# Dummy identity products ahead of the score products of three narrow attentions

## The chip, the cores and the metric

The kernel runs on the 8 cores of one Trainium2 chip, one launch, no exchange between cores. Each core takes one sequence of the batch (512 tokens of width 128) through all layers, with its own group of the grouped feed-forward weights. The time is that of the slowest core, in microseconds (us) on the device. Before the change it is 501.69 us (median of 3 runs, 500.92 to 505.46).

## The reference

Eight residual steps follow each other, each on a layer-normed input. Three of them are narrow attentions with 16 heads of only 8 numbers each. One works within patches of 128 tokens:

```python
xp = x.reshape(B * n, P, D)                      # P = 128: patches
scores = jnp.einsum('bhtd,bhTd->bhtT', q, k) / jnp.sqrt(jnp.asarray(D_HEAD, x.dtype))
w = jax.nn.softmax(scores, axis=-1)
out = jnp.einsum('bhtT,bhTd->bhtd', w, v)
```

Two work within sequences: `L1_attn_a` on sequences of 128 and `L1_attn_b` on 256 tokens in the form of their own inputs, but here both are called on x with its 512 tokens, so that each head has 512 x 512 scores. The other steps are a product-key feed-forward (twice), a wide attention with 16 heads of 64 numbers, and a grouped linear feed-forward (twice). All of it is in float32.

## The kernel before

The program is a row of stages: patch attention, feed-forward `ffn0`, wide attention, `ffn1`, sequence attention `attn1`, linear `lin0`, sequence attention `attn2`, linear `lin1`. Every stage ends with a barrier. Each engine has its own instruction list, in the order in which the code writes it, and the engines meet at semaphores. No scheduler moves anything.

The change touches `narrow_attention`, which builds the patch attention (`local=True`) and both sequence attentions (`local=False`). Its heads are 8 wide, so queries and keys are spread over 32 rows a head (three parts of a split precision, and a row for the maximum). Within patches a product of scores uses 32 rows of TensorE's array, within sequences 64. A softmax needs two products of the same scores. The maxima product (L514 within patches, L515 within sequences) has queries on the partitions, and VectorE reduces it to row maxima (L381, L385). TensorE turns these maxima (L558), VectorE copies them out (L392), and a DMA on SyncE's queue (L263) puts them into a row of the queries. Then the product for the exponentials (L521, L522) has the keys on the partitions with the maximum already subtracted, and ScalarE takes the exponential (L330). TensorE weighs the values with the result (L579, L582).

TensorE's list has a lead-in and a loop. The lead-in runs the maxima products of steps 0 to 2 and, between them, products that spread the next queries and keys (L463). The loop runs step by step the maxima product of step n + 3 together with the exponential product of step n, the turn of the maxima of step n + 2, and the weighing of values for earlier heads. Its first two passes also spread the last group. Within patches there are 8 steps of two units (a unit fills one of three PSUM banks with four 128 x 128 scores), within sequences 16 steps of four units (a unit is one 128 x 512 product). A maxima product may start when the bank that it writes has been reduced (`wait_for_max`), an exponential product when its bank has been read and its row of maxima has landed (`wait_for_exp`). `score_pairs` is the step within patches, `score_units` that within sequences.

`keep_clock_up` (L646) already exists. It multiplies the identity by itself, four times side by side, into a bank that is not yet in use: two such products while a stage waits for its normed input, and one after the projections. Nobody reads what it writes.

Of the kernel before, what the change touches and what calls it, by code (L numbers as in the profile page):

```python
# [19 lines left out]
P = 128  # L20
CORES = 8
TILES = 4
# [116 lines left out]
def narrow_attention(nc, stage, x, ident, banks, weights, spread, local, start=None, prefetch=None):  # L139
# [10 lines left out]
    UNITS = 2 if local else TILES  # L150
# [9 lines left out]
    def heads_at(step):  # L160
        return ORDER[2 * step:2 * step + 2] if local else ORDER[step:step + 1]

    def kind_of(head):
        return 0 if local else head % 2
# [21 lines left out]
    def copied(n, group, kind=None):  # L186

        return copies.index((n, group, kinds[n] - 1 if kind is None else kind)) + 1

    ctx = ExitStack()  # L190
    with ctx:
# [18 lines left out]
        ps_max = [s.ps() for j in range(3)]  # L210
# [214 lines left out]
        def _(pe):  # L425
            def tile(t):
                return slice(P * t, P * (t + 1))
# [3 lines left out]
            if out_major:  # L431
# [4 lines left out]
                last.then_inc(w_full, 1)  # L436

            keep_clock_up(pe, ps_max[0], ident, 2)
            wq, wk, wv, wo = ((w if out_major else raw)[:, n, :] for n in range(4))
            for t in range(TILES):  # L440
# [12 lines left out]
            last.then_inc(proj_full["q"], 1)  # L453
            pe.matmul(ps_proj["k"], wk, xnT[:], start=True, stop=True).then_inc(proj_full["k"], 1)
            keep_clock_up(pe, ps_max[0], ident, 1)

            def spread_group(n, group):
# [23 lines left out]
            def operands(step, unit):  # L481
                head = heads_at(step)[unit if local else 0]
                j = head % GROUP
                rows = slice(32 * j, 32 * (j + 1)) if local else slice(64 * (j // 2), 64 * (j // 2 + 1))
                return q_rows[rows, head // GROUP, kind_of(head), :], k_rows[rows, head // GROUP, :]

            def wait_for_max(step, unit):

                index = step * UNITS + unit
                head = heads_at(step)[unit if local else 0]  # L490
                if step == 0:
                    pe.wait_ge(first_q_done, 1)
                    pe.wait_ge(copy_done, copied("k", 0) if local else copied("q", 0))
                elif unit == 0 or local:
                    group = head // GROUP
                    if group:
                        pe.wait_ge(copy_done, copied("q", group, kind_of(head)))
                if index >= 3:
                    pe.wait_ge(max_done, index - 2)

            def wait_for_exp(step, unit):
                if unit == 0:
                    pe.wait_ge(maxrow_in[step % 2], 16 * (step // 2 + 1))
                index = UNITS * step + unit
                if index >= 3:
                    pe.wait_ge(exp_done, index - 2)
                else:
                    pe.wait_ge(copy_done, copied("k" if index else "q", max(index, 1)))

            def scores_for_max(step, unit, t=None):  # L510
                q, k = operands(step, unit)
                bank = ps_max[(UNITS * step + unit) % 3]
                if local:
                    return pe.matmul(bank[:, tile(t)], q[:, tile(t)], k[:, tile(t)], start=True, stop=True)  # L514
                return pe.matmul(bank, q[:, tile(unit)], k, start=True, stop=True)  # L515

            def scores_for_exp(step, unit, t=None):
                q, k = operands(step, unit)
                bank = ps_exp[(UNITS * step + unit) % 3]
                if local:  # L520
                    return pe.matmul(bank[:, tile(t)], k[:, tile(t)], q[:, tile(t)], start=True, stop=True)  # L521
                return pe.matmul(bank, k[:, tile(unit)], q, start=True, stop=True)  # L522

            def score_pairs(max_step, exp_step):

                for unit in range(UNITS):
                    if max_step is not None:
                        wait_for_max(max_step, unit)
                    if exp_step is not None:
                        wait_for_exp(exp_step, unit)  # L530
                for t in range(TILES):
                    for unit in range(UNITS):
                        if max_step is not None:
                            last = scores_for_max(max_step, unit, t)
                            if t == TILES - 1:
                                last.then_inc(max_full, 1)
                        if exp_step is not None:
                            last = scores_for_exp(exp_step, unit, t)
                            if t == TILES - 1:
                                last.then_inc(exp_full, 1)  # L540

            def score_units(max_step, exp_step, units):

                for unit in units:
                    if max_step is not None:
                        wait_for_max(max_step, unit)
                        scores_for_max(max_step, unit).then_inc(max_full, 1)
                    if exp_step is not None:
                        wait_for_exp(exp_step, unit)
                        scores_for_exp(exp_step, unit).then_inc(exp_full, 1)  # L550
# [44 lines left out]
            for step in range(LEAD):  # L595
                if local:
                    score_pairs(step, None)
                    if step:
                        max_transpose(step - 1)
                else:  # L600
                    score_units(step, None, (0, 1))
                    if step:
                        max_transpose(step - 1)
                    score_units(step, None, (2, 3))
                if step == 0:
                    pe.wait_ge(b_done["q"], 1)
                    spread_group("k", 2)
                elif step == 1:
                    pe.wait_ge(copy_done, copied("v", 0))
                    spread_group("q", 2)  # L610
            for step in range(STEPS):
                max_step = step + LEAD if step + LEAD < STEPS else None
# [30 lines left out]
            last.then_inc(misc_full, 1)  # L643

def keep_clock_up(pe, bank, ident, products):  # L646

    for n in range(products):
        pe.matmul(bank, ident[:], ident[:].unsqueeze(1).to_broadcast([P, TILES, P]), start=True, stop=True)  # L650

class Norms:
# [125 lines left out]
def product_key_ffn(nc, stage, x, ident, banks, weights, fold=False, load_later=None):  # L779
# [13 lines left out]
    with ctx:  # L793
# [261 lines left out]
        def _(pe):  # L1055
            if fold:
                weights.turn_on_tensor(pe, sets[0], ident)
            else:
                keep_clock_up(pe, sets[0][0], ident, 2)
# [842 lines left out]
```

## Time and profile before

| | us |
|---|---|
| median of 3 runs | 501.69 |
| profiled execution, its own time | 501.72 |
| span of its slowest core (core 2), first to last instruction | 499.6 |
| spans of the eight cores | 495.5 to 499.6 |
| TensorE busy | 420.1 (84% of the span) |
| VectorE busy | 304.5 (61%) |
| ScalarE busy | 264.6 (53%) |

### The profile page before, as it was taken

The page shows a single profiled execution, that of the slowest core. Times are in us where ns is not written, and L with a number is a line of the kernel's source. Part 1 is how long each engine was busy: PE and PEld are TensorE (multiplying, and loading weights), DVE is VectorE, ACT ScalarE, POOL GpSimd, SP SyncE. Part 2 cuts the span into 40 slices and gives each one's busy share as a digit, 9 for nine tenths or more (in the row PEclk, how much of TensorE's full clock was granted, in tenths as well). Part 3 has the DMA queues.
Part 4 walks back from the last instruction along what each step waited for, and adds up shares of the span by engine and source line. Part 5 has one row for each costly group of instructions (what it writes and reads, how often), then busy time and mean ns, then how long its engine had stood idle before and what let it go on. Part 6 is the DMA issues. An engine that isn't in the chain of part 4 may idle for free. (4 is left out here: it accounts for less than half of the span.)

```text
span 499.6 us, 6475 instructions; the slowest of 8 cores (495.5 to 499.6 us)
## 1 busy us (share of the span) xinstructions
PE 420.1 (84%) x2210; PEld 236.8 (47%) x2210; DVE 304.5 (61%) x710; ACT 264.6 (53%) x490; POOL 131.8 (26%) x111
## 2 busy tenths in 40 slices
PE   6788683894778999999997668899999779999974
PEld 3465531693454555656553248754433365443322
DVE  3551369976685666665035999357994134889703
ACT  2354258541777768773421956055877214477740
POOL 3700065303026446555604732010000021000001
PEclk9855697999799999999998979995999859559998
DMA  3410150000000000000003000000000000000000
GB/s 99 101 18 3 39 130 0 1 1 2 0 0 0 2 0 2 2 0 1 0 1 74 1 1 1 0 0 3 1 3 0 1 0 1 2 1 2 1 2 21
DMA packets 14432, 6.52 MB, mean 13 GB/s; under 512 B 9056, under 2 KB 13792, under 8 KB 14400
## 3 DMA queue, kind: packets, MB, share of 16 engines
q1 hardware_dynamic: 13728, 4.66, 3.9%
q0 software_dynamic: 672, 1.45, 1.5%
q8 instruction: 18, 0.29, 0.2%
q14 instruction: 14, 0.11, 0.1%
HBM read 5.71 MB, written 0.26 MB: 12 GB/s over the span
## 5 line engine op out<-in xcount | busy, mean ns | idle before, releaser
L385 DVE TENSOR_REDUCE attn_rowmax<-banks 128x1 f32<-128x512 f32 x128 | 81.3, 680 | 13.4 <-PE banks L515 12.9
L330 ACT ACTIVATE attn_probs<-banks 128x512 f32<-128x512 f32 x128 | 67.8, 601 | 23.8 <-PE banks L522 23.5
L1532 DVE TENSOR_REDUCE wide_rowmax<-banks 128x1 f32<-128x512 f32 x64 | 43.9, 691 | 31.3 <-PE banks L1632 30.9
L515 PE MATMUL banks<-attn_k_rows,attn_q_rows 64*128 64x512 f32 x128 | 61.6, 563 | 1.1 <-DVE attn_rowmax L385 1.0
L522 PE MATMUL banks<-attn_q_rows,attn_k_rows 64*128 64x512 f32 x128 | 58.5, 533 | 0.9 <-ACT attn_probs L330 0.9
L1465 ACT ACTIVATE wide_probs<-banks 128x512 f32<-128x512 f32 x64 | 36.8, 596 | 31.3 <-PE banks L1661 29.0
L515 PEld LDWEIGHTS banks<-attn_k_rows,attn_q_rows 64*128 64x128 f32 x128 | 25.7, 229 | 34.0 <-issue 22.7
L681 POOL MEMSET lin_power<- 128x4 f32 x2 | 0.2, 102 | 138.3 <-POOLq L50 138.3
L1411 POOL TENSOR_TENSOR wide_part_sums<-wide_probs 128x512 f32<-128x512 f32 x15 | 19.1, 1273 | 65.8 <-ACT wide_probs L1465 65.8
L1675 PE MATMUL banks<-wide_probs,wide_v 128*64 128x512 f32 x128 | 34.2, 616 | 0.0
L582 PE MATMUL banks<-attn_probs,spread_v_one 128*32 128x512 f32 x256 | 33.7, 616 | 0.0
L1090 PE MATMUL banks<-ffn_diag,ffn_gate 128*128 128x128 f32 x256 | 30.1, 276 | 2.6 <-DVE ffn_gate L1009 2.6
L1090 PEld LDWEIGHTS banks<-ffn_diag,ffn_gate 128*128 128x128 f32 x256 | 29.4, 192 | 4.0 <-DVE ffn_gate L1009 3.0
L881 POOL TENSOR_TENSOR ffn_pair<-ffn_sim 128x2048 f32<-128x2048 f32 x8 | 30.1, 3776 | 4.1 <-ACT ffn_sim L912 4.1
L1632 PE MATMUL banks<-wide_k_aa,wide_q_ab 128*128 128x512 f32 x64 | 26.5, 419 | 3.9 <-ACT wide_k_aa L1450 1.5
L1001 DVE SCALAR_TENSOR_TENSOR ffn_gate<-ffn_pair,ffn_best,ffn_gate 128x512 f32<-128x512 f32 x32 | 29.3, 972 | 0.0
L522 PEld LDWEIGHTS banks<-attn_q_rows,attn_k_rows 64*128 64x128 f32 x128 | 24.6, 214 | 8.4 <-issue 5.0
L1660 PE MATMUL banks<-wide_q_ab,wide_k_aa 128*128 128x512 f32 x64 | 26.3, 410 | 0.5 <-ACT wide_probs L1465 0.5
L1661 PE MATMUL banks<-wide_q_am,wide_k_b 65*128 65x512 f32 x64 | 25.3, 396 | 0.0
L1078 PE MATMUL banks<-ffn_xnT,ffn_w_wg 128*128 128x512 f32 x16 | 11.2, 788 | 16.7 <-DVE ffn_mlp_silu L1029 16.7
L650 PE MATMUL banks<-ident 128*128 128x512 f32 x30 | 18.2, 728 | 6.6 <-PEq L50 5.1
L937 ACT ACTIVATE ffn_gate<-ffn_pair,ffn_neg_best 128x512 f32<-128x512 f32 x32 | 20.4, 707 | 0.0
(271 smaller groups left out, 800.8 us busy)
## 6 DMA issues: line engine op xcount, KB each, us to landing
wide_w_q_whole<-in_L_attn_b_kernel_dram SPq DMA_DIRECT2D x1, 512.0 KB, 5.0
wide_w_k_whole<-in_L_attn_b_kernel_dram SPq DMA_DIRECT2D x1, 512.0 KB, 7.4
wide_w_wv<-in_L_attn_b_kernel_dram SPq DMA_DIRECT2D x1, 512.0 KB, 8.3
wide_w_wo<-in_L_attn_b_WO_dram SPq DMA_DIRECT2D x2, 256.0 KB, 5.4
lin_w_w<-in_L_ffn_W_dram SPq DMA_DIRECT2D x2, 256.0 KB, 4.1
attn_q_rows<-attn_maxT SPq DMA_DIRECT2D x32, 2.0 KB
x<-in_L_attn_a_x_dram SPq DMA_DIRECT2D x1, 256.0 KB, 3.2
ffn_w_wq<-in_L_ffn_Wq_dram SPq DMA_DIRECT2D x1, 256.0 KB, 4.4
```

What stands on the lines that cost most here:

```text
L330: act.activation(probs[:, slot, first:first + SEQ], ps_exp[(UNITS * step + unit) % 3], ACT.Exp, scale=D ** -0.5).then_inc(exp_done, 1)
L385: dve.tensor_reduce(rowmax[:, step % 2, u:u + 1], bank, AX.X, ALU.max).then_inc(max_done, 1)
L515: return pe.matmul(bank, q[:, tile(unit)], k, start=True, stop=True)
L522: return pe.matmul(bank, k[:, tile(unit)], q, start=True, stop=True)
L582: last = pe.matmul(pv_banks[group][32 * j:32 * (j + 1), :], lhs, probs[:, slot, SEQ * kt:SEQ * (kt + 1)], start=(kt == 0), stop=(kt == TIL ...
L881: pool.tensor_tensor(pair[:, n], sim[:, n, 0, :, 0:ROWS].unsqueeze(3) .to_broadcast([P, PK_HEADS, ROWS, KEYS]), sim[:, n, 1].unsqueeze(2). ...
L1001: dve.scalar_tensor_tensor(gate[:, b, h, :], pair[:, n, h].rearrange("p a k -> p (a k)"), best[:, n, h, TOP - 1:TOP], gate[:, b, h, :], AL ...
L1090: last = pe.matmul(ps_gate[b][:, P * c:P * (c + 1)], gate[:, b, h, P * c:P * (c + 1)], diag[:, b, h, :], start=(h == 0), stop=(h == PK_HEA ...
L1465: act.activation(probs[:, pair % 2, h, SEQ * kt:SEQ * (kt + 1)], ps_exp[j % 2], ACT.Exp, scale=SCALE)\
L1532: dve.tensor_reduce(rowmax[:, pair % 2, unit:unit + 1], ps_max[unit % 2], AX.X, ALU.max)\
L1632: pe.matmul(ps_max[unit % 2], q_ab[:, pair % SLOTS, h, tile(t)], k_aa[:, pair % SLOTS, h, :], start=True, stop=True).then_inc(max_full, 1)
L1675: last = pe.matmul(ps_pv[D * j:D * (j + 1), :], v[:, kt, D * head:D * (head + 1)], probs[:, pair % 2, j, SEQ * kt:SEQ * (kt + 1)], start=( ...
```

## The change

Two calls of `keep_clock_up` are added, and the function gets a width. An added call issues one product of the identity with two copies of itself: 128 rows, 128 columns of weights, 256 columns out, float32. It is written into the bank that the maxima product behind it fills, after the waits for that bank, and the maxima product overwrites it.

```diff
--- before.py
+++ after.py
@@ -528,6 +528,9 @@
                         wait_for_max(max_step, unit)
                     if exp_step is not None:
                         wait_for_exp(exp_step, unit)
+                if max_step is not None:
+
+                    keep_clock_up(pe, ps_max[(UNITS * max_step) % 3], ident, 1, 2)
                 for t in range(TILES):
                     for unit in range(UNITS):
                         if max_step is not None:
@@ -544,6 +547,9 @@
                 for unit in units:
                     if max_step is not None:
                         wait_for_max(max_step, unit)
+                        if exp_step is None:
+
+                            keep_clock_up(pe, ps_max[(UNITS * max_step + unit) % 3], ident, 1, 2)
                         scores_for_max(max_step, unit).then_inc(max_full, 1)
                     if exp_step is not None:
                         wait_for_exp(exp_step, unit)
@@ -643,11 +649,12 @@
             last.then_inc(misc_full, 1)
 
 
-def keep_clock_up(pe, bank, ident, products):
+def keep_clock_up(pe, bank, ident, products, tiles=TILES):
 
 
     for n in range(products):
-        pe.matmul(bank, ident[:], ident[:].unsqueeze(1).to_broadcast([P, TILES, P]), start=True, stop=True)
+        pe.matmul(bank[:, 0:tiles * P], ident[:], ident[:].unsqueeze(1).to_broadcast([P, tiles, P]),
+                  start=True, stop=True)
```

In the patch attention this makes 8 products: one ahead of each of the three lead-in steps, and one ahead of each of the first five passes of the loop, which are those that still have maxima to compute. In each sequence attention it makes 12: one ahead of each of the 4 maxima products of the 3 lead-in steps. The loops of the sequence attentions, the wide attention and the feed-forwards keep their lists. Lines behind the first call move down by 3 to 6; the identity products, L650 before, are L656.

On TensorE, from the last spreads before the patch attention's lead-in to the first pass of its loop, the list with the change reads as follows (L656 is the identity product, L514 and L521 are score products of patches, L564 turns maxima, L463 spreads).

```order
L463 MATMUL banks<-patch_q_b,spread_matrix 128x512
L656 MATMUL banks<-ident 128x256
L514 MATMUL banks<-patch_k_rows,patch_q_rows 128x128 x8
L463 MATMUL banks<-patch_k_a,spread_matrix 128x512
L463 MATMUL banks<-patch_k_b,spread_matrix 128x512
L656 MATMUL banks<-ident 128x256
L514 MATMUL banks<-patch_k_rows,patch_q_rows 128x128 x8
L564 MATMUL banks<-ident,patch_rowmax 8x128
```

Before the change the two rows of L656 are not there, and the score products follow the spreads directly.

On TensorE, the lead-in of the first sequence attention before the change, from the last spread ahead of it to the turn of the first maxima (L515 is the maxima product, L558 the turn):

```order
L463 MATMUL banks<-attn_q_b,spread_matrix 128x512
L515 MATMUL banks<-attn_k_rows,attn_q_rows 128x512 x4
L463 MATMUL banks<-attn_k_a,spread_matrix 128x512
L463 MATMUL banks<-attn_k_b,spread_matrix 128x512
L515 MATMUL banks<-attn_k_rows,attn_q_rows 128x512 x2
L558 MATMUL banks<-ident,attn_rowmax 4x128
```

And the same place with the change, its first step and half of the second:

```order
L463 MATMUL banks<-attn_q_b,spread_matrix 128x512
L656 MATMUL banks<-ident 128x256
L515 MATMUL banks<-attn_k_rows,attn_q_rows 128x512
L656 MATMUL banks<-ident 128x256
L515 MATMUL banks<-attn_k_rows,attn_q_rows 128x512
L656 MATMUL banks<-ident 128x256
L515 MATMUL banks<-attn_k_rows,attn_q_rows 128x512
L656 MATMUL banks<-ident 128x256
L515 MATMUL banks<-attn_k_rows,attn_q_rows 128x512
L463 MATMUL banks<-attn_k_a,spread_matrix 128x512
L463 MATMUL banks<-attn_k_b,spread_matrix 128x512
L656 MATMUL banks<-ident 128x256
```

Four maxima products in a row have become four pairs of an identity product and a maxima product. Nothing else changed places.

## Rows read from the trace of the kernel before

**Rows 1.** The page's slices, 12.5 us a digit: TensorE busy and its granted clock.
```profile
PE   6788683894778999999997668899999779999974
...
PEclk9855697999799999999998979995999859559998
```
**Rows 2.** Cores: span and mean granted TensorE clock.
```profile
core 1: 498.5 us, clock 0.876
core 2: 499.6 us, clock 0.876
```
**Rows 3.** Stretches, core 2: length, busy of PE, PEld, DVE, ACT, POOL, clock, DMA.
```profile
30.50:35.50 5.00, 5.00 (x68) 3.52 (x66) 3.22 (x7) 2.96 (x6) 0.00 (x0) 0.50 0.02 5
...
42.00:50.00 8.00, 6.66 (x71) 4.47 (x64) 0.55 (x2) 3.36 (x7) 0.00 (x0) 0.50 0.00 1
...
332.40:334.90 2.50, 2.09 (x8) 1.02 (x7) 1.98 (x4) 1.57 (x3) 0.00 (x0) 1.00 0.00 0
334.90:340.90 6.00, 6.00 (x13) 2.73 (x14) 4.88 (x10) 1.95 (x3) 0.00 (x0) 0.51 0.00 0
340.90:352.00 11.10, 11.10 (x36) 5.15 (x35) 9.09 (x17) 8.49 (x16) 0.00 (x0) 0.50 0.01 3
352.20:366.00 13.80, 13.40 (x82) 4.85 (x80) 13.68 (x26) 10.86 (x22) 0.00 (x0) 1.00 0.01 1
...
430.40:447.50 17.10, 17.10 (x58) 7.14 (x56) 14.37 (x27) 12.78 (x23) 0.00 (x0) 0.50 0.00 1
```
**Rows 4.** PE in order of time, patch attention: start, length, instruction, idle before.
```profile
1.54 3.78 PE L650 MATMUL banks<-ident 128*128 128x512 f32 x4 [1.54 <-POOL ident L1799]
...
26.40 0.44 PE L514 MATMUL banks<-patch_k_rows,patch_q_rows 32*128 32x128 f32 x1 [4.20 <-DMA patch_q_rows<-patch_maxT]
...
28.35 0.62 PE L463 MATMUL banks<-patch_k_b,spread_matrix 32*128 32x512 f32 x1
28.46 0.44 PE L514 MATMUL banks<-patch_k_rows,patch_q_rows 32*128 32x128 f32 x1
...
35.53 0.47 PE L514 MATMUL banks<-patch_k_rows,patch_q_rows 32*128 32x128 f32 x1
```
**Rows 5.** PE in order of time, first sequence attention, opening to the loop.
```profile
322.24 1.88 PE L650 MATMUL banks<-ident 128*128 128x512 f32 x4
...
329.85 0.39 PE L463 MATMUL banks<-attn_q_b,spread_matrix 32*128 32x512 f32 x1
330.17 1.16 PE L475 MATMUL banks<-attn_w,attn_xnT 128*128 128x128 f32 x8
...
332.39 0.96 PE L515 MATMUL banks<-attn_k_rows,attn_q_rows 64*128 64x512 f32 x3
...
340.92 0.62 PE L522 MATMUL banks<-attn_q_rows,attn_k_rows 64*128 64x512 f32 x1
```
**Rows 6.** The same of the second sequence attention, first maxima and first exponential product.
```profile
421.56 0.96 PE L515 MATMUL banks<-attn_k_rows,attn_q_rows 64*128 64x512 f32 x3
...
430.37 0.62 PE L522 MATMUL banks<-attn_q_rows,attn_k_rows 64*128 64x512 f32 x1
```
**Rows 7.** DVE in order of time, first sequence attention's lead-in and loop.
```profile
332.92 3.89 DVE L385 TENSOR_REDUCE attn_rowmax<-banks 128x1 f32<-128x512 f32 x6 [1.90 <-PE banks L515]
...
345.63 1.29 DVE L385 TENSOR_REDUCE attn_rowmax<-banks 128x1 f32<-128x512 f32 x2 [1.00 <-PE banks L515]
```
**Rows 8.** Stretches of cores 1, 3 and 7, first sequence attention's lead-in.
```profile
331.00:341.00 10.00, 9.98 (x20) 4.47 (x20) 6.79 (x13) 3.69 (x7) 0.00 (x0) 0.50 0.00 0
...
331.00:341.00 10.00, 9.98 (x22) 4.16 (x20) 7.97 (x15) 2.83 (x6) 0.00 (x0) 0.50 0.00 0
...
328.50:330.80 2.30, 2.30 (x7) 1.48 (x7) 0.13 (x1) 2.30 (x5) 0.00 (x0) 0.70 0.00 0
```
**Rows 9.** PE in order of time on core 1, the same lead-in.
```profile
331.35 2.43 PE L515 MATMUL banks<-attn_k_rows,attn_q_rows 64*128 64x512 f32 x4
...
341.08 0.62 PE L522 MATMUL banks<-attn_q_rows,attn_k_rows 64*128 64x512 f32 x1
```

## The prediction

> **What bounds the kernel now.** The change adds work to TensorE alone, so the question is where TensorE sets the pace and at which clock. I read the page's slices first: TensorE is busy nearly throughout, and the granted clock dips in the slices that hold the patch attention (the third to the fifth) and in some later ones [rows 1]. No barrier runs between cores, and their mean clocks are close [rows 2], so one core can be read for all, and the slowest sets the time. Then I asked for stretches [rows 3]. In the patch loop (30.50 to 35.50) TensorE is busy 5.00 us of 5.00 at clock 0.50, while VectorE has 3.22 and ScalarE 2.96: TensorE at half clock is the bound there. In the lead-in of the first sequence attention the clock is 1.00 at first (332.40 to 334.90) and then falls, and stays at 0.50 over the first passes of the loop (340.90 to 352.00): TensorE 11.10 us of 11.10, VectorE 9.09. Once it is up again (352.20 to 366.00), VectorE is busy 13.68 of 13.80 and sets the pace. So a higher clock is worth the 2.0 us that VectorE idles in that first stretch, and in the second sequence attention 17.10 - 14.37 = 2.7 us [rows 3]. TensorE's order of time [rows 4 to 6, 9] gives the durations, VectorE's [rows 7] what waits.
>
> **Cost of one dummy.** Four instructions of 512 columns, two products, take 3.78 us at half clock [rows 4] and 1.88 us at full clock [rows 5]. An instruction alone ends later than its columns need, so the spacing is what counts: 0.43 us at full clock (three spacings and a last one of 0.59 us make 1.88), and 0.85 at half clock. An added product has half the columns and also two instructions: 0.43 us at full clock, 0.85 at half clock. A change between products of 32 or 64 rows and products of 128 adds about 0.1 us each way: the 32-row product at 329.85 needs about 0.21 us for its columns, and the 128-row one starts 0.32 later [rows 5].
>
> **Patch attention, loop: five dummies.** The loop runs at half clock from its first product on [rows 3, 4]. Would dummies lift it? The nearest row is the stretch 42.00 to 50.00, where score products of 32 rows alternate with value products of 128 rows and turns of 128 x 128: still 0.50 throughout. One dummy in over 3 us is not a denser mix than that, so I take half clock. On the other side of the bound, full clock, see the second rival. In the lists each pass then holds 0.85 + 0.1 = 0.95 us more. Two of the five come behind a spread, and there more is lost: the spread of 28.35 and the score product of 28.46 use different rows and run side by side [rows 4], but a product of all 128 rows has to wait until the spread is out, about 0.5 us later. So 3 x 0.95 + 2 x 1.45 = 5.7 us. TensorE has no idle time between 30.50 and 35.50 to hide that, and VectorE and ScalarE only follow it. The five passes start at 26.40 and the fifth at 35.53, 2.3 us apart; I expect 3.2 to 3.7.
>
> **Patch attention, lead-in: three dummies.** The second and third lie in the shadow of the wait for the first row of maxima, in which TensorE idles 4.20 us [rows 4]: nothing, unless the DMA became faster; without that cover they would cost 0.5 us each. The first delays the maxima that this DMA carries by 0.5 to 0.8 us. Its landing may move by all of that or, if the transfer waits for something else, not at all. I take 0.5. Patch attention: +6.2 us, between 2 (most of it overlapped) and 7.
>
> **Sequence attentions, lead-in: 12 dummies each.** Now the first maxima product starts at 332.39 and the first exponential product at 340.92, 8.5 us [rows 5]; in the second 421.56 to 430.37, 8.8 us [rows 6]. VectorE's reductions come 0.64 us apart or closer (six within 3.89 us) [rows 7], 12 of them and two copies of maxima make about 8. With the change a unit on TensorE is 0.43 (dummy) + 0.1 + 0.21 (512 columns) + 0.1 = 0.84 us at full clock. That is longer than a reduction, so TensorE becomes the bound, and the three banks do not help, as they only let it run ahead. Twelve units are 10.1 us; two spreads of about 0.7 (two products and two changes; four of them before 332.39 are 0.23 to 0.34 apart) and two turns of about 0.25 make 12.0. That is +3.5 and +3.2 us. VectorE has no slack in the loop to catch up.
> Which clock? A lead-in of 128-row products is most like the opening at 322.24 [rows 5], which runs at full clock, so I take full clock wherever the lead-in starts with it, as on core 2 (1.00 in 332.40 to 334.90) [rows 3].
>
> **What comes back.** The clock is then still up when the loop starts. There two passes that spread the last group cost VectorE 1.00 us of waiting at half clock [rows 7], where one of the two is shown. But the loop itself gets no dummies, and its products are those beside which the clock stayed at 0.50 in 340.90 to 352.00 [rows 3]. I expect the clock to fall in the second or third pass: one of the two waits is saved, 1.0 us an attention, between 0 and the 2.0 and 2.7 us named above. -2.0 us in all. Next late after that is TensorE again, in the passes before and when the weighing of values begins.
>
> **Sum.** Against the profiled execution's own 501.72 us (its span is 499.6, and the median of the runs is 501.69, so the same): 501.7 + 6.2 + 6.7 - 2.0 = 512.6 us.
>
> **Rivals.**
> *The lead-in runs cold.* On cores 1, 3 and 7 the clock had fallen just before the first maxima product of the first sequence attention: core 1 and core 3 show 0.50 over the whole of 331.00 to 341.00, core 7 already 0.70 in 328.50 to 330.80 [rows 8]. No dummy stands ahead of that point. There a unit is 0.85 + 0.1 + 0.43 + 0.1 = 1.5 us; twelve are 18, with spreads (1.3) and turns (0.3) 21.2 us, against 9.7 us now (331.35 to 341.08) [rows 9]: +11.5 instead of +3.5 less 1.0. With core 1's span 1.1 us below core 2's, 512.6 + 9.0 - 1.1 = 520.5 us if the clock stays down to the end of the lead-in, about 516 if dummies lift it half way. It decides whether on any core the fall comes before the dummies, and in this execution it did on three. Against it: the place of the fall differs from core to core, and core 2 does not show it. Chance 0.32.
> *The clock stays up everywhere; no slower.* The dummies keep it at 1.00 in both loops and in the patch attention. Sequences: 6.7 - 2.0 - 2.7 = +2.0 us. Patch loop: half of 2.3 us a pass, plus 0.43 + 0.2 for the dummy, is 1.8, 0.5 less a pass, 2.5 in all; behind it TensorE's 6.66 us in 42.00 to 50.00 [rows 3] would halve, of which I keep 2.5, as ScalarE's copies stand in the same chain. 501.7 + 2.0 - 5.0 = 498.7 us. It decides whether one dummy a pass changes the clock. The Trainium skill speaks for it, in "TensorE: Matmul & The Clock Gate", section "Loop structure matters more than you think": whether products stay warm follows from the loop's nest, back-to-back products good, long waits between them bad. The rows here do not bear that out by busy time alone: TensorE is busy 5.00 of 5.00 us in the patch loop and 11.10 of 11.10 in the sequence loop, both at 0.50 [rows 3]; by that rule neither would have been cold to begin with, and the sum would be that of this rival. Chance 0.12.
> *Part of the cost is hidden.* If the lead-ins of the sequences stay at VectorE's pace, as dummy and product overlap more than the 0.84 us a unit, only the patch attention pays, less 1.0 us: 501.7 + 6.2 - 1.0 = 506.9; the same if the patch attention pays 2 and the lead-ins half. For it: VectorE needs about 8 of the 8.5 us already. Against it: identity products follow one another at exactly their columns' time [rows 5]. Chance 0.14.
>
> **The numbers.** My forecast, 512.6 us, has 0.42. Its own range is 508 to 516: patch 2 to 7, refund 0 to 4.7. The range over the cases is 505 to 521: it leaves out the clock that stays up and the worst of the cold lead-ins. One per cent is 5.0 us, about what a measurement of this kernel can tell from no change. Faster by more than that (below 496.7) needs the second rival with all its upper bounds: 0.05. Within it, the rest of that rival and a part of the third: 0.14. Slower (above 506.7): 0.81.
>
> **What would show it.** After the change, the patch loop's passes lie 3.2 to 3.7 us apart at clock 0.50 (under 2.3 at 1.00 if the second rival holds). In the sequences' lead-ins the clock is 1.00, from first dummy to first exponential product 12 us, VectorE waits for L515's successor at 0.84 us a unit, and the clock falls in the loop's second or third pass; a core with 0.50 there shows 21 us instead. Wrong would make me: dummies that overlap with score products, a clock that rises in the patch loop, or a loop that stays at 1.00 without dummies.

## The result, and the profile after

The kernel before took 502.36 us (median of 4 executions, 500.92 to 505.46), the changed kernel 526.51 us (4 executions, 524.50 to 528.04): 1.0466 times as long, 95% interval 1.039 to 1.0543. The ratio counts only executions in which neither die was slowed, so it is not quite that of the two medians. The change is slower, as forecast, but by 24 us and not by 11, and outside the range of 505 to 521. The forecast's cold rival was priced at 520.5.

The cores no longer agree as they did in [rows 2]. The list of cores gives for each its span and mean granted clock:

```profile
core 1: 522.3 us, clock 0.867
core 2: 506.5 us, clock 0.910
...
core 5: 522.6 us, clock 0.873
```

Cores 0, 2, 4 and 6 end at 506 to 509, core 3 at 515.3, and cores 1, 5 and 7 at 521 to 523; the profiled execution's own time is 524.50. In every execution on record at least three cores had spans over 519 us, not always the same ones. So an early core and a late one have to be read side by side. First the granted clock in the page's slices, which are now those of core 5, against [rows 1]:

```profile
PEclk8855697998899999999998699955599988999997
```

The three digits 5 in the clock's second half are the lead-in and the first passes of the first sequence attention. In [rows 1] the same attention shows one such digit.

TensorE in order of time, core 2 (start, length, instruction), first sequence attention. L656 is the dummy, L515 the maxima product, L522 the exponential product:

```profile
337.16 0.70 PE L656 MATMUL banks<-ident 128*128 128x256 f32 x2
337.79 0.49 PE L515 MATMUL banks<-attn_k_rows,attn_q_rows 64*128 64x512 f32 x1
338.21 0.70 PE L656 MATMUL banks<-ident 128*128 128x256 f32 x2
...
351.07 0.39 PE L522 MATMUL banks<-attn_q_rows,attn_k_rows 64*128 64x512 f32 x1
```

The same list on core 1:

```profile
338.79 1.22 PE L656 MATMUL banks<-ident 128*128 128x256 f32 x2
339.94 0.79 PE L515 MATMUL banks<-attn_k_rows,attn_q_rows 64*128 64x512 f32 x1
340.66 1.22 PE L656 MATMUL banks<-ident 128*128 128x256 f32 x2
...
363.45 0.62 PE L522 MATMUL banks<-attn_q_rows,attn_k_rows 64*128 64x512 f32 x1
```

An identity product that was added is called a dummy here, and a lead-in is cold when it runs at 0.50 (1.2 GHz) from its start. A unit (dummy and maxima product) takes 1.05 us on core 2 and 1.87 on core 1, and from first dummy to first exponential product it is 13.9 us against 24.7. The stretches say why. Core 2: patch loop, lead-in, loop of the first sequence attention (length, busy of PE, PEld, DVE, ACT, POOL, clock, DMA):

```profile
24.50:50.60 26.10, 23.94 (x200) 14.77 (x204) 8.77 (x21) 9.87 (x18) 0.27 (x1) 0.50 0.06 7
...
337.16:351.07 13.91, 13.91 (x45) 6.52 (x45) 7.98 (x13) 3.54 (x6) 0.00 (x0) 1.00 0.01 1
351.07:394.56 43.49, 41.19 (x230) 15.47 (x228) 36.18 (x71) 34.49 (x67) 0.00 (x0) 1.00 0.01 2
```

Core 1: the spreads ahead of the lead-in, the lead-in, the first passes of the loop:

```profile
335.07:338.50 3.43, 3.37 (x17) 2.28 (x16) 1.45 (x3) 1.78 (x4) 1.27 (x1) 1.00 0.00 0
338.79:363.45 24.66, 24.66 (x46) 10.63 (x46) 7.98 (x13) 3.48 (x6) 0.00 (x0) 0.50 0.00 1
363.45:376.00 12.55, 12.55 (x43) 6.11 (x39) 10.41 (x20) 9.72 (x18) 0.00 (x0) 0.50 0.00 1
```

Same instructions, TensorE busy without a gap in both, and the clock is 1.00 in the one and 0.50 in the other. On core 1 it stood at 1.00 until 338.5 and fell 0.2 us before the first dummy; it came back at 376, well into the loop. Cores 5 and 7 did the same, 0.2 us after the first dummy and 0.3 us ahead of it. In the second sequence attention all eight lead-ins ran at 1.00.

Put together from such rows, in us, for core 2 and core 1. Each cell has the length of the piece before the change, after it, and the difference; the first row has the time at which the first lead-in starts:

| piece | core 2 | core 1 |
|---|---|---|
| start to the first lead-in | 332.4 to 337.2: +4.8 | 331.4 to 338.8: +7.4 |
| lead-in, first sequence attention | 8.5 to 13.9: +5.4 | 9.7 to 24.7: +14.9 |
| its loop, first to last exponential product | 46.0 to 43.5: -2.5 | 47.4 to 45.8: -1.6 |
| from there to the second lead-in | 34.6 to 32.0: -2.6 | 32.0 to 33.1: +1.1 |
| lead-in, second sequence attention | 8.8 to 13.9: +5.1 | 8.6 to 13.9: +5.3 |
| its loop | 47.5 to 43.5: -4.0 | 47.7 to 43.6: -4.2 |
| rest | 21.8 to 22.6: +0.8 | 21.7 to 22.6: +0.8 |
| sum | +7.0 (span 499.6 to 506.5, +6.9) | +23.7 (span 498.5 to 522.3, +23.8) |

The patch loop on core 2, in TensorE's order of time (four of its five dummies, and the first score products behind two of them):

```profile
24.58 1.19 PE L656 MATMUL banks<-ident 128*128 128x256 f32 x2 [1.05 <-DMA patch_q_rows<-patch_maxT]
25.70 0.47 PE L514 MATMUL banks<-patch_k_rows,patch_q_rows 32*128 32x128 f32 x1
...
28.20 1.22 PE L656 MATMUL banks<-ident 128*128 128x256 f32 x2
29.36 0.47 PE L514 MATMUL banks<-patch_k_rows,patch_q_rows 32*128 32x128 f32 x1
...
31.86 1.22 PE L656 MATMUL banks<-ident 128*128 128x256 f32 x2
...
35.38 1.22 PE L656 MATMUL banks<-ident 128*128 128x256 f32 x2
```

Passes are 3.5 to 3.7 us apart where they were 2.3 [rows 4], at clock 0.50, and the loop from first to last exponential product takes 26.1 us on seven cores and 26.3 on core 3, against 20.9 on all eight before: +5.2. That stretch holds four of the five dummies. The fifth stands ahead of it, behind the wait, and delays it by another 1.12 us (24.58 to 25.70). The wait of 4.20 us for the first row of maxima [rows 4] has shrunk to 1.05. Of the difference 2.1 us is the lead-in's list, which has grown; the other 1.0 us is that the row landed sooner behind the last four spreads (8.3 us after the first of them, against 9.3).

VectorE, core 2, in the lead-in and in the loop behind it:

```profile
339.38 0.69 DVE L385 TENSOR_REDUCE attn_rowmax<-banks 128x1 f32<-128x512 f32 x1 [0.36 <-PE banks L515]
...
353.26 2.46 DVE L385 TENSOR_REDUCE attn_rowmax<-banks 128x1 f32<-128x512 f32 x4
```

In the lead-in it waits 0.36 us for nearly every maxima product, as the slower unit demands. In the loop it reduces four in a row without a wait and sets the pace again: the wait of 1.00 us in [rows 7] is gone, because the clock is up.

### The profile page after: what moved, and what is told of

Read it like the earlier page. It is cut to its first block and busy times, and to the rows that moved or that the text cites. A ratio compares the mean times of both kernels' runs of the same rounds, so it can differ in the third digit from the quotient of the medians.

```text
span 522.6 us, 6603 instructions; the slowest of 8 cores (506.3 to 522.6 us)
## 1 busy us (share of the span) xinstructions
PE 449.6 (86%) x2274; PEld 248.0 (47%) x2274; DVE 305.5 (58%) x710; ACT 264.1 (51%) x490; POOL 131.6 (25%) x111
## 5 line engine op out<-in xcount | busy, mean ns | idle before, releaser
L385 DVE TENSOR_REDUCE attn_rowmax<-banks 128x1 f32<-128x512 f32 x128 | 82.4, 680 | 30.4 <-PE banks L515 30.0
L515 PE MATMUL banks<-attn_k_rows,attn_q_rows 64*128 64x512 f32 x128 | 61.1, 542 | 0.3 <-DVE attn_rowmax L385 0.2
L522 PE MATMUL banks<-attn_q_rows,attn_k_rows 64*128 64x512 f32 x128 | 55.6, 505 | 0.9 <-ACT attn_probs L330 0.9
L656 PE MATMUL banks<-ident 128*128 128x256 f32 (+1 forms) x94 | 48.3, 617 | 8.5 <-PEq L50 5.1
L515 PEld LDWEIGHTS banks<-attn_k_rows,attn_q_rows 64*128 64x128 f32 x128 | 24.6, 211 | 38.6 <-issue 29.8
L656 PEld LDWEIGHTS banks<-ident 128*128 128x128 f32 x94 | 19.1, 243 | 25.5 <-issue 21.2
L522 PEld LDWEIGHTS banks<-attn_q_rows,attn_k_rows 64*128 64x128 f32 x128 | 23.6, 202 | 8.8 <-issue 5.0
L1668 PE MATMUL banks<-wide_q_am,wide_k_b 65*128 65x512 f32 x64 | 25.3, 395 | 0.0
```

What stands on the lines that cost most here:

```text
L385: dve.tensor_reduce(rowmax[:, step % 2, u:u + 1], bank, AX.X, ALU.max).then_inc(max_done, 1)
L656: pe.matmul(bank[:, 0:tiles * P], ident[:], ident[:].unsqueeze(1).to_broadcast([P, tiles, P]), start=True, stop=True)
```

## The experiments

**Theory.** Three terms: the patch loop pays for five products at half clock and gets no clock for it; a sequence lead-in at full clock costs some 5 us and its loop returns 2.5 to 4; a lead-in that begins at 0.50 stays there and costs 15. On the cold cores the clock falls from 0.3 us before the first dummy to 0.2 us behind it, so the dummies stand too late. **Rival:** the dummies of the patch attention shift the later stages, and that is what makes the lead-ins cold. The experiments ran on three chips, on each of which the kernel before takes 526.9 to 527.4 us and not 501.7: the traces there hold 0.81 over long stretches in which [rows 3] show 1.00. This 0.81 is a granted value of its own and not, as was said of PEclk ahead, a mean over two levels. Each run is therefore compared with the kernel before on the same chip. Where no ratio is given, the times of the two kernels do not overlap. On the first of the three ran sequence dummies alone, patch dummies alone, the bridge and the kernel without the product behind the projections; on the third the dummies that stand in nobody's way; on the second all else.

**Sequence dummies alone.** The call in `score_pairs` goes, the 12 products of each sequence lead-in stay.

```diff
-                if max_step is not None:
-
-                    keep_clock_up(pe, ps_max[(UNITS * max_step) % 3], ident, 1, 2)
```

> The change without the patch attention's 8 dummies; the sequence lead-ins keep their 12 each. Theory (the clock falls on some cores just ahead of a sequence lead-in, and its dummies then run at half clock): the fall needs no patch dummies, so some cores still run a lead-in of about 24.7 us at clock 0.50, and the time is the changed kernel's less the 5 to 6 us of the patch loop, about 520. Rival (the patch dummies shift the later stages so that the clock falls where it did not before): with the patch attention as before, all cores enter the lead-ins as in the kernel before, at most 3 of 8 cold in the first and none in the second, and the time is 505 to 515. A third reading, that the dummies are dear on every core alike, gives equal spans on all cores, within 4 us of each other as before.

Measured: 543.98 us (542.65 to 545.04) against 527.41, +16.6. The patch loop is back at 20.9 us. Lead-ins that are cold from the start (24.6 to 24.7 us) are still there: cores 0 and 2 in the first attention, core 3 in the second. Core 0, the spreads ahead and the lead-in:

```profile
346.86:350.40 3.54, 3.54 (x17) 2.66 (x16) 1.21 (x3) 1.94 (x4) 1.26 (x1) 0.81 0.00 0
350.84:375.50 24.66, 24.66 (x44) 10.64 (x45) 7.98 (x13) 3.33 (x6) 0.00 (x0) 0.50 0.00 1
```

There is no patch dummy in this kernel, so the rival falls: cold lead-ins don't need them. (Nor did they in the kernel before, where [rows 8] show three.) New here: on cores 1, 4 and 7 the clock was 0.81 throughout the first lead-in (16.1 us), and on cores 3, 5 and 6 it fell from 0.81 to 0.50 amid the dummies, 2.3 to 7.8 us after the first (20.5 to 23.5 us).

**Patch dummies alone.** The other call goes.

```diff
-                        if exp_step is None:
-
-                            keep_clock_up(pe, ps_max[(UNITS * max_step + unit) % 3], ident, 1, 2)
```

> The change without the sequence lead-ins' dummies; the patch attention keeps its 8. Theory: the patch loop takes 26.1 us instead of 20.9 at clock 0.50 and nothing else changes, 502 + 5.2 = about 507, spans of the cores within 5 us of each other. Rival (shifted stages): attentions behind it lose more than 2 us against the kernel before, time over 510.

Measured: 534.52 us (532.98 to 536.04) against 527.41, +7.1. The patch loop takes 26.1 us on seven cores and 26.9 on core 3, and the stretch over it on core 0 has one clock:

```profile
27.47:53.60 26.13, 24.06 (x209) 15.11 (x210) 8.75 (x20) 9.86 (x18) 0.00 (x0) 0.50 0.01 2
```

The lead-ins of the sequences are 8.1 to 9.7 us, as before the change. So the patch attention's term is 7.1 us here, where 6.2 was forecast, and the two halves add up: 16.6 + 7.1 = 23.7, with 22.3 measured for the whole change on the second chip (below).

**A bridge.** If the clock falls during the 3.7 us of spreads and small products ahead of the first dummy, one product of the identity among them should prevent it. It stands between the values' products (L475) and the last four spreads.

```diff
+            if not local:
+                keep_clock_up(pe, ps_max[2], ident, 1, 2)
             spread_group("k", 1)
             spread_group("q", 1)
```

> The change with one more dummy of 256 columns in each sequence attention, between the value projections and the two spreads that stand ahead of the lead-in. Theory: the clock no longer falls there on any core, every sequence lead-in runs at 1.00 in about 13.9 us and its loop in 43.5 us, all spans are those of the warm cores of the changed kernel, 506 to 510, plus 0.7 us for each added dummy: 510 to 512. Rival (the half clock has another cause, such as what the other cores of the die do): some lead-ins stay at 0.50 and the time stays over 520.

> The changed kernel once more, beside the following three. Theory (three terms: the patch loop 5.2 us at half clock, 1 to 3 us for a sequence attention whose lead-in keeps the clock, about 14 us for one whose clock falls just ahead of it): about 24 us over the kernel before on the same chip, with at least one core cold in a lead-in of 24.7 us. Rival (the 24 us belonged to the state of the first chip): a difference outside 18 to 30 us.

Measured: with the bridge 551.24 us (548.53 to 551.97) against 527.41, +23.8. The changed kernel without it, on the second chip, 549.19 us (547.88 to 550.76) against 526.91, +22.3. The bridge does what it was put there for and yet brings nothing; its expectation of 510 to 512 us failed. No lead-in is cold at its start any more; the changed kernel without it has one (core 4, 24.7 us). But core 1 shows what comes in its place (spreads, then 4.3 us from the bridge on, then the rest of the lead-in):

```profile
354.75:357.24 2.49, 2.49 (x13) 1.92 (x13) 1.21 (x3) 0.97 (x2) 1.27 (x1) 0.81 0.00 0
357.24:361.50 4.26, 4.26 (x14) 2.08 (x12) 0.69 (x1) 2.73 (x5) 0.00 (x0) 0.81 0.00 0
361.80:382.50 20.70, 20.70 (x39) 8.85 (x40) 7.18 (x12) 1.95 (x3) 0.00 (x0) 0.50 0.00 1
```

From 0.81 the clock falls in the midst of the dummies, on cores 0, 1, 6 and 7, and their lead-ins take 22.3 to 25.3 us from the bridge on. Cores 2 to 5 stood at 1.00, stay there (15.5 us, 1.65 of them from the bridge to the first dummy), and end at 525 to 527, some 20 us ahead of the others. Without the bridge cores 0, 1, 3 and 7 fell from 0.81 in the same way. Where the clock stands at 0.81 the price is thus the same by another way: a fall within the lead-in.

**Bridge and sequence dummies, no patch dummies.** The edit of the first experiment and that of the bridge together.

> No patch dummies; the sequence lead-ins keep 12 dummies each and get one more of 256 columns ahead of the two spreads in front of the lead-in. Theory: where the granted clock is 1.00, no lead-in is cold, a lead-in takes 13.9 us and its loop 43.5, and the time is that of the kernel before plus 2 x (1 to 3) us plus 1.3 for the bridges: 3 to 7 us over it. Where the clock granted is 0.81 the lead-in may still fall to 0.50 half way, as it did with the bridge on the second chip, and the time is 15 to 22 us over. Rival (the fall ahead of the lead-in has nothing to do with what TensorE does there): cold lead-ins as in the changed kernel, 15 us and more over, at any clock.

Measured: 543.99 us (540.52 to 559.21) against 526.91, +17.1; without the bridge it was +16.6. Again no cold start, and again four cores (0, 1, 6, 7) that fell from 0.81 inside the first lead-in (22.5 to 25.3 us from the bridge on). The bridge is worth nothing here, which repeats the finding above.

**Without the product behind the projections.** The opposite move: the dummy that the kernel before already had ahead of the spreads is left out in the sequence attentions, so that the clock should fall earlier and on more cores.

```diff
-            keep_clock_up(pe, ps_max[0], ident, 1)
+            if local:
+                keep_clock_up(pe, ps_max[0], ident, 1)
```

> The change without the one dummy of 512 columns that both kernels have behind the projections of a sequence attention, some 5 us ahead of the lead-in. Theory: more cores enter lead-ins at half clock, most cores in one of the two and several in both; a core with both cold stands at about 506.5 + 2 x 14 - 1.7 for the products left out, so the time is 525 to 535 though work was taken away. Rival (dummies cost what they cost, wherever the clock stands): 526.5 - 1.7 = about 525, and the number of cold lead-ins stays at 3 or 4 of 16.

Measured: 566.61 us (565.78 to 575.46), 1.0756 times the kernel before (1.0687 to 1.0826), +39. 14 of the 16 lead-ins are cold now, 24.6 to 24.7 us each; the other two, core 1 and core 5 in the second attention, take 13.9. Core 0, before the fall, after it, and the lead-in:

```profile
354.80:357.70 2.90, 2.66 (x12) 1.86 (x12) 1.68 (x3) 0.91 (x2) 1.28 (x1) 0.81 0.00 0
357.90:359.90 2.00, 2.00 (x6) 1.15 (x5) 0.00 (x0) 1.45 (x3) 0.00 (x0) 0.50 0.00 0
359.90:384.56 24.66, 24.66 (x46) 10.63 (x45) 7.98 (x13) 3.22 (x5) 0.00 (x0) 0.50 0.00 0
```

Of the cold ones 13 fell 1.5 to 4.1 us ahead of the first dummy and one (core 5) 0.1 us behind it. What comes before the lead-in decides its clock, and twelve dummies in it do not bring the clock back in 24 us. That is the strongest evidence for the third term. In its favour too: of the 80 lead-ins in five traces without a bridge and with the product behind the projections (the first two experiments, the changed kernel again, and below the kernel before and the one with products on other rows), 12 begin cold, to within 0.2 us; of the 80 in the five with a bridge, none.

**Fewer dummies.** One dummy a step in place of one a unit, so 3 a lead-in, with the bridge and without the patch dummies; and the bridge alone on the kernel before.

```diff
-                        if exp_step is None:
+                        if exp_step is None and unit == 0:
```

> As the one before, but one dummy for each of the three steps of a sequence lead-in instead of four. Theory: the lead-in costs 2 to 3 us less at full clock; a core that is cold loses only 3 x 1.3 us. If three dummies keep the clock up, the loop takes 43.5 us and the time is 0 to 5 us under the kernel before; if they do not, the clock falls in the lead-in as before the change and the time is 2 to 6 us over. Rival (the number of dummies in the lead-in does not matter): the same time as with twelve.

> The kernel before with nothing but the one dummy of 256 columns ahead of the two spreads in front of each sequence lead-in. Theory: no lead-in starts cold, but the clock falls inside the lead-in, 2 to 5 us behind its start, on every core; time within 1% of the kernel before, 0 to 2 us over. Rival (a bridge alone keeps the clock through the lead-in into the loop): loops of 43.5 us, 3 to 6 us under the kernel before.

Measured: with three, 531.87 us (531.79 to 532.58), ratio 1.0084 (1.0058 to 1.0110), +5.0. With the bridge alone 526.04 us (525.31 to 527.39), ratio 0.9986 (0.9956 to 1.0015): the same as before. In both no lead-in begins cold, and in both the clock falls in every one of the 16, 4.3 to 6.9 us after the bridge with three dummies and 3.1 to 5.9 without. With the bridge alone, core 0 from the bridge on:

```profile
348.65:354.30 5.65, 5.30 (x18) 2.68 (x16) 3.04 (x5) 3.43 (x6) 0.00 (x0) 0.81 0.00 0
354.40:374.80 20.40, 20.40 (x62) 9.34 (x65) 17.62 (x35) 13.76 (x25) 0.00 (x0) 0.50 0.01 2
```

So three dummies neither hold the clock nor pay: the cost in time falls with their number (12, 3, 0 give +17.1, +5.0, -0.9, the last not told apart from nothing), and no number tried is better than none.

**Dummies that stand in nobody's way.** A product of the identity uses all 128 rows and cannot run beside the maxima product. What if the added product uses the 64 rows that the maxima product leaves free? On the kernel before, ahead of each of the 12 maxima products, keys of those rows are multiplied by themselves into a bank of the exponentials that is still free; nobody reads it.

```diff
+            def other_rows(step, unit):
+
+                head = heads_at(step)[0]
+                half = 1 - (head % GROUP) // 2
+                rows = slice(64 * half, 64 * (half + 1))
...
+                bank = ps_exp[0 if step == 1 else 2]
+                pe.matmul(bank, k_rows[rows, 0, tile(unit)], k_rows[rows, 0, :], start=True, stop=True)
...
+                        if exp_step is None:
+                            other_rows(max_step, unit)
```

> The kernel before, for its trace beside the two that follow. Both theories: patch loop 20.9 us, sequence lead-ins 8 to 10 us, clock fallen inside or just ahead of every sequence lead-in, loops of 46 us and more. On a chip that grants 0.81 in whole stretches the time is near 527, else near 502.

> The kernel before, with another kind of dummy in the sequence lead-ins and none else: ahead of each of the 12 maxima products one product of the same size (64 rows, 512 columns) on the other 64 rows of the array, keys by keys into a bank that is free. Theory (what the identity dummies cost is TensorE's time in line with the maxima products, as they use all 128 rows; what they bring is a clock that lasts into the loop): these run beside the maxima products as the loop's pairs do, so the lead-in stays at 8 to 10 us. Where it starts at 1.00 the clock stays up, the loop takes 43.5 us, and the time is 1 to 5 us under the kernel before; a core that is cold at the start loses nothing. Rival (any further product in the lead-in delays the maxima as the identity does): lead-ins of 11 us and more, 3 us or more over the kernel before.

> As the one before, plus the dummy of 256 columns ahead of the two spreads in front of each lead-in (0.65 us each). Theory: no lead-in starts cold, so all cores get the loop at the high clock: 2 to 6 us under the kernel before. Rival (pairs of 64-row products do not hold the clock in the lead-in, only the loop's do): falls inside the lead-in as before, time 0 to 2 us over the kernel before.

Measured: 525.72 us (521.09 to 538.66), ratio 0.9970 (0.9937 to 1.0003), so not told apart from the kernel before; with the bridge 525.57 us (523.29 to 536.88), ratio 0.9958 (0.9935 to 0.9981), some 2 us faster: the only kernel tried whose interval lies below 1, by less than one per cent, and not told apart from the one without the bridge. The profiled execution of the kernel before on this chip took 527.99. TensorE on core 7 of the kernel without the bridge, with the added products (L550) and the maxima products (L515):

```profile
350.85 0.55 PE L550 MATMUL banks<-attn_k_rows 64*128 64x512 f32 x1
350.86 0.55 PE L515 MATMUL banks<-attn_k_rows,attn_q_rows 64*128 64x512 f32 x1
351.23 0.43 PE L550 MATMUL banks<-attn_k_rows 64*128 64x512 f32 x1
351.24 0.43 PE L515 MATMUL banks<-attn_k_rows,attn_q_rows 64*128 64x512 f32 x1
351.50 0.43 PE L550 MATMUL banks<-attn_k_rows 64*128 64x512 f32 x1
```

The two of a pair start 0.01 us apart. The second pair comes 0.38 us behind the first and the third 0.27 behind the second, about what 512 columns need at 0.81 (0.21 us at 1.00, divided by 0.81: 0.26). The Trainium skill tells of this in "TensorE: Matmul & The Clock Gate", section "The mechanism" of Part 3: products in different rows of the array overlap. The trace agrees. The lead-ins are 7.0 to 9.8 us long, like those of the kernel before on this chip (8.0 to 9.7). On cores 0 and 7 the clock then did not fall at all in the first attention. Core 7, lead-in and loop:

```profile
350.86:358.12 7.26, 6.86 (x32) 3.26 (x32) 6.50 (x13) 3.37 (x6) 0.00 (x0) 0.81 0.00 0
358.12:405.30 47.18, 45.68 (x229) 17.29 (x229) 36.74 (x73) 34.58 (x67) 0.00 (x0) 0.81 0.01 2
```

The kernel before, core 7, from the first maxima product, on the same chip:

```profile
349.77:353.80 4.03, 3.68 (x12) 1.80 (x11) 3.32 (x6) 2.11 (x4) 0.00 (x0) 0.81 0.00 0
353.90:370.90 17.00, 17.00 (x50) 8.01 (x50) 14.28 (x28) 11.14 (x20) 0.00 (x0) 0.50 0.01 2
```

So the same number of extra products, on rows that lie idle, costs nothing; the price of the change lies in products that shut the others out. But the clock still falls on most cores. In the trace of either kernel it does so in or just ahead of 8 of the 16 lead-ins, and in 5 (without the bridge) and 7 (with it) more in the loop behind; only 3 and 1 of the 16 attentions hold it. That little is gained fits this, though no run separates the two. The theory of the bridged one, that all cores get the loop at the high clock, failed.

## Why the prediction was wrong

**What held.** The change is slower, TensorE sets the pace in the lead-ins once dummies are in them, and the patch loop pays at half clock. On cores 0, 2, 4 and 6 both lead-ins ran at 1.00, as forecast.

**The step that failed: which core decides.** The prediction held that "one core can be read for all", as the cores' mean clocks are close. Its forecast took "full clock wherever the lead-in starts with it, as on core 2", and gave the cold lead-in 0.32 although the time is that of the slowest of eight cores and [rows 8] showed the clock low or falling on three of them at that very place. Mean clocks hide the place of the fall: both cores of [rows 2] have 0.876, and one of them, core 1, ran its first lead-in at 0.50 [rows 8]. In the kernel before the clock fell on every core in both sequence attentions, from 0.5 us ahead of the first maxima product to 4.7 us behind it. There it matters little where (lead-ins of 8.5 and 9.7 us on cores 2 and 1); with the change it is worth 10.8 us (24.7 against 13.9), and one core in eight is enough. The cold lead-in on cores 1, 5 and 7, 24.5 to 24.7 us, is what the time of 524.50 shows in place of the forecast's 12. At least three cores were late in every execution. The chance of the fall should have been taken for any of eight cores, not for one.

**The size of the cold case.** It was priced at 21.2 us for the lead-in and 520.5 in all; measured 24.7 and 524.5 (the profiled execution). The term that was too small is the change between 64-row and 128-row products, 0.1 us each way. Core 2's rows give 0.63 - 0.43 = 0.20 and 0.42 - 0.21 = 0.21 us at full clock, core 1's 1.15 - 0.85 = 0.30 and 0.72 - 0.43 = 0.29 at half. A unit is thus 1.05 and not 0.84 us, or 1.87 and not 1.5; over twelve that is 2.5 and 4.4 us. Spreads and turns had been priced 0.6 and 1.0 us too high, so the lead-ins came out 1.9 and 3.5 us over their prices of 12.0 and 21.2. The 0.1 had been read from one pair, a spread of 32 rows and a product of 128 behind it [rows 5]. That pair still takes 0.32 us after the change (a spread at 336.84 on core 2, the dummy at 337.16); that is 0.11 beyond the spread's 0.21 of columns, and a 64-row product ahead of the dummy, or the way back, takes twice as much.

**The refund.** Forecast 1.0 us an attention, as the clock would fall in the second or third pass of a loop without dummies. On core 2 it does not: both loops hold 1.00, the first over all 43.49 us. Of the thirteen loops that started at 1.00 five did see it fall, 5 to 10 us into the loop, but only for 3 to 10 us. On core 2 both loops together return 6.5 us, where the forecast had 2.0 and its bound 4.7; a loop that stays at 1.00 without dummies was named there as what would make it wrong. Even so the two lead-ins lose 10.5, where 6.7 was forecast. The two errors nearly cancel on such a core: +4.0 for the sequences against a forecast of +4.7. That this sum comes close is luck.

**The patch attention.** +6.2 forecast, +7.1 measured with the patch dummies alone; passes 3.5 to 3.7 us apart as forecast. The loop's five dummies were priced at 5.7 and cost 5.2 + 1.1 = 6.3. Of the lead-in's three, 1.1 us came through on core 1 (from its spreads to the first exponential product 8.2 us before and 10.5 after, less the 1.1 of the loop's first dummy), where 0.5 was forecast; on core 2 nothing did, as the row of maxima landed sooner. Core 1 shows where the first one costs more than its columns. Before, the first score products ran beside the spreads, 0.02 us apart:

```profile
17.03 0.50 PE L463 MATMUL banks<-patch_k_a,spread_matrix 32*128 32x512 f32 x1
17.05 0.32 PE L514 MATMUL banks<-patch_k_rows,patch_q_rows 32*128 32x128 f32 x1
```

With a product of 128 rows between them they no longer do; on the same core after the change they come behind the spreads and the dummy, 1.73 us later, where 0.5 to 0.8 was forecast:

```profile
17.83 0.39 PE L463 MATMUL banks<-patch_q_b,spread_matrix 32*128 32x512 f32 x1
18.15 0.70 PE L656 MATMUL banks<-ident 128*128 128x256 f32 x2
18.78 0.33 PE L514 MATMUL banks<-patch_k_rows,patch_q_rows 32*128 32x128 f32 x2
```

**The rivals.** The clock that stays up everywhere fell: the patch loop is at 0.50 throughout. The page cited for it (the Trainium skill, "TensorE: Matmul & The Clock Gate", section "Loop structure matters more than you think") asks for back-to-back products; here the same lead-in, busy 13.91 of 13.91 us on one core and 24.66 of 24.66 on another, ran at 1.00 and at 0.50, so the measurement decides against taking busy time as the sign. The hidden cost fell too: a maxima product starts 0.63 us behind its dummy, whose columns take 0.43, so the two do not overlap.

**What stays open.** Why the clock, standing at 0.81, falls amid the dummies, while a clock that was at 1.00 more than 0.2 us behind the first of twelve dummies held to the end of every lead-in: the runs show such falls on three or four cores in each of four kernels, and no experiment took it apart. What the bridge is worth where the clock stands at 1.00 is open as well: in the first result's trace each late core (1, 5 and 7) had one cold start and no later fall in a lead-in, but the bridge was run only on chips with 0.81. Also open are up to 3 us that the feed-forwards, which the change does not touch, took longer on cores 0, 3 and 5 of the changed kernel.

## What to carry to other kernels

Where a state of the hardware differs from core to core, price an edit for the worst core, and take the chance that any one of them meets it. A product that is meant only to keep TensorE's clock up does nothing for work that the fall precedes, so look where the clock falls first. One ahead of that place took away the cold starts here, but won no time. On rows of the array that the work beside it leaves free such a product cost nothing; a product of all rows shuts out its neighbours and costs its columns plus two changes (1.05 us a unit at 1.00, of which 0.4 are changes). Work added to a lead-in on which nothing but latency depends must be paid back in the loop behind it, so compare both in the trace: here 5 us were paid for 2.5 to 4.

## What the runs showed of the hardware

- The same list of products, without idle time, ran at 1.00 on one core and at 0.50 on another for its whole length, according to the clock with which it began (13.91 and 24.66 us).
- The loop of a sequence attention that was entered at 1.00 held it to its end on core 2 (43.49 us) and in eight of thirteen such loops. The first passes of the same loop, entered at 0.50, stayed there for 11.10 us in [rows 3] and for 12.55 us on core 1 after the change.
- A third granted value, 0.81, lasts for whole attentions on the chips of the experiments (47.18 us in the rows above). The Trainium skill, "TensorE: Matmul & The Clock Gate", "Seeing it yourself" in Part 1, describes such a value, 13/16, as a limit on current that takes a whole die. The rows agree with the value; they agree less with the whole die, as cores 2 and 3 stood at 1.00 at the start of the first lead-in with the bridge, and cores 0 and 1 of their die, at the same place of the program, at 0.81. On the other die it was cores 4 and 5 against 6 and 7.
